# Three groups in work in the first routing, and new places for the parts of attention

### Which function is being tuned?

```python
x = x + 0.5 * ffn(layernorm(x))      # 8 experts, 2 of them per token, capacity 1280 rows each
x = x + attn(layernorm(x))           # gated delta rule, 8 heads of 32, then a dense MLP 256 -> 1024 -> 256
x = x + 0.5 * ffn(layernorm(x))      # the same experts again

# routing, in each ffn
logits = xf @ router_w.T             # (8192, 256) x (256, 8)
probs  = softmax(logits); topw, topi = top_k(probs, 2)

# recurrence, in attn, per sequence and head
Sg = exp(g_t) * S
S  = Sg + (b_t * k_t) outer (v_t - k_t @ Sg)
o_t = q_t @ S
```

### Which lines change?

In the first routing DVE no longer works through four groups in rounds (four times moments, then four times normalise and keep). In each turn it now takes the moments of one group, normalises the group before and keeps the logits of the group three back. PE transposes group g + 1 and then rates group g, where it transposed and rated the same group.

```diff
-                for t in range(GROUPS // U):
-                    for u in range(U):
-                        moments(t * U + u)
-                    for u in range(U):
-                        normal(t * U + u)
-                        if u > 0:
-                            keep(t * U + u - 1)
-                    keep(t * U + U - 1)
+                for g in range(GROUPS + 3):
+                    if g < GROUPS:
+                        moments(g)
+                    if 0 <= g - 1 < GROUPS:
+                        normal(g - 1)
+                    if 0 <= g - 3 < GROUPS:
+                        keep(g - 3)
...
             def pe():
-                for g in range(GROUPS):
+                def turn(g):
                     u, pair = g % U, g % 3
                     nc.tensor.wait_ge(xn_ready, g + 1)
                     need(nc.tensor, xt_ready, g - 2)
...
                     t.then_inc(turned, 1)
+
+                def rate(g):
+                    u = g % U
                     nc.tensor.wait_ge(xt_ready, g + 1)
                     need(nc.tensor, logit_kept, g - 1)
...
                     m.then_inc(logit_mm, 1)
+
+                turn(0)
+                for g in range(GROUPS):
+                    if g + 1 < GROUPS:
+                        turn(g + 1)
+                    rate(g)
```

In attention no instruction is added or left out; numbers of places change on PE, ACT and DVE. Most of PE's are a renumbering by one or three. What changes PE's order around the chain of chunks is this (back1's products, and the first dense layer of the MLP in back2, L894):

```diff
                     for ch in range(NC):
-                        yield (7, 12, 14, 18)[ch]
+                        yield (8, 13, 17, 21)[ch]
...
-                        yield (10, 12, 16, 18)[ch]
+                        yield (11, 15, 19, 21)[ch]
...
                             if f % 2 == 0:
-                                yield (11, 11, 11, 13)[2 * k2 + f // 2]
+                                yield (12, 12, 14, 16)[2 * k2 + f // 2]
```

So the state products of chunk 1 now stand ahead of the third pair of MLP columns, and the update product of chunk 1 behind it. On ACT the copy of the last chunk moves from 13 to 16, most of the parts of back2 and front move one place forward; on DVE the updates of the state, the polynomial of the decay (chain) and rows of the solve move by up to five places:

```diff
 # ACT, back1: the four copies L993
-                        yield (10, 13, 13, 13)[ch]
+                        yield (9, 13, 13, 16)[ch]
...
 # DVE, chain
-                        yield (6, 22, 22, 22, 22, 24, 24)[(15 - k) // 2]
+                        yield (6, 19, 19, 19, 19, 24, 24)[(15 - k) // 2]
...
 # DVE, solve
-                        yield (8, 8, 8, 8, 17, 17, 21, 21, 26, 8, 8, 8, 18, 18, 23, 23, 8, 8, 8, 8, 17, 17, 21, 21, 26, 8, 8, 8, 8, 16)[j - 1]
+                        yield (8, 8, 8, 8, 17, 17, 22, 22, 23, 8, 8, 8, 18, 18, 25, 25, 8, 8, 8, 8, 17, 17, 22, 22, 23, 8, 8, 8, 8, 16)[j - 1]
...
 # DVE, back1: the four updates of the state
-                        yield (9, 13, 15, 20)[ch]
+                        yield (9, 12, 15, 21)[ch]
...
 # DVE, back2: the two halves of the MLP's activation
-                        yield (12, 19)[k2]
+                        yield (13, 20)[k2]
```

More of the change, by code:

```diff
@@ L776, in head @@
                 def head(n):
-                    yield 20
+                    yield 23
                     pe_.wait_ge(h_ready, n + 1)
                     turned(h, 4, h_turned, hT_ready, n + 1)
-                    yield 23
+                    yield 26
                     pe_.wait_ge(hT_ready, n + 1)
@@ L797, in front @@
                         freed[no] = (silu, 2 * n + i + 1)
-                    yield 6
+                    yield 7
                     sums = bank[:, 0, 16:16 + 3 * H]
@@ L808, in front @@
                     freed[0] = (dc_ready, n + 1)
-                    yield 15
+                    yield 18
                     pe_.wait_ge(qg_ready, n + 1)
                     turned(flat(qg), 3, qg_turned, qgT_ready, n + 1)
-                    yield 17
+                    yield 20
                     pe_.wait_ge(tq_ready, n + 1)
@@ L832, in back1 @@
                     freed[4] = (W_ready, n + 1)
-                    yield 4
+                    yield 5
                     pe_.wait_ge(kvg_ready, 3 * n + 2)
@@ L862, in back1 @@
                     freed[5] = (us_ready, 4 * (n + 1))
-                    yield 18
+                    yield 21
                     pe_.wait_ge(Bc_ready, n + 1)
@@ L881, in back2 @@
                     freed[7] = (x1a_ready, n + 1)
-                    yield 8
+                    yield 9
                     pe_.wait_ge(h2_ready, n + 1)
@@ L899, in back2 @@
                             if f % 2 == 0:
-                                yield (19, 19, 21, 22)[f // 2]
+                                yield (22, 22, 24, 25)[f // 2]
                             if f == 0:
@@ L909, in route @@
                 def route(n):
-                    yield 5
+                    yield 6
                     pe_.wait_ge(xn2_ready, n + 1)
                     turned(xn2[n % 2], 1, xn2_turned, xn2T_ready, n + 1)
-                    yield 9
+                    yield 10
                     pe_.wait_ge(xn2T_ready, n + 1)
@@ L943, in chain @@
                     z = chain4[:, 1, :]
-                    yield 1
+                    yield 0
                     sc.wait_ge(ba_copied, B * (g + 1))
@@ L947, in chain @@
                     sc.activation(nbeta4[g % 2][:, :, :], ba4[g % 2][:, :, 0:H], ACT.Tanh, scale=0.5).then_inc(tanh_beta, 1)
-                    yield 5
+                    yield 4
                     sc.wait_ge(z_in, g + 1)
@@ L954, in front @@
                     for i, (no, mm) in enumerate(((3, qk_mm), (2, vg_mm))):
-                        yield (2, 6)[i]
+                        yield (2, 5)[i]
                         sc.wait_ge(mm, n + 1)
@@ L976, in blocks @@
                     b, q = n % B, n % 2
-                    yield 0
+                    yield 1
                     sc.wait_ge(TT_ready, n // B + 1)
@@ L984, in back1 @@
                 def back1(n):
-                    yield 7
+                    yield 6
                     sc.wait_ge(W_mm, n + 1)
@@ L1003, in back2 @@
                     sc.activation(flat(ogT), bank[:, 4, 0:KD * P], ACT.Copy).then_inc(ogT_ready, 1)
-                    yield 4
+                    yield 3
                     need(sc, x1a_ready, n)
                     sc.activation(xa[:, :], x1[n % XRING][:, :], ACT.Identity, bias=nrm[n % XRING][:, 2:3], scale=nrm[n % XRING][:, 0:1]).then_inc(xa_ready, 1)
-                    yield 4
+                    yield 3
                     sc.wait_ge(x1a_ready, n + 1)
                     sc.activation(junk[:, :], x1a[:, :], ACT.Square, accum_out=sq_sum[:, :]).then_inc(square_b, 1)
-                    yield 8
+                    yield 7
                     sc.wait_ge(rms_b, n + 1)
@@ L1013, in back2 @@
                     sc.activation(h2[:, :], x1a[:, :], ACT.Copy, scale=rstd_b[:, :]).then_inc(h2_ready, 1)
-                    yield 11
+                    yield 10
                     sc.wait_ge(h2_turned, n + 1)
@@ L1026, in route @@
                 def route(n):
-                    yield 9
+                    yield 8
                     sc.wait_ge(xn2_turned, n + 1)
@@ L1075, in chain @@
                     own(v.scalar_tensor_tensor(p_, p_, 2.0, y_, ALU.mult, ALU.add))
-                    yield 29
+                    yield 24
                     v.wait_ge(tanh_beta, g + 1)
@@ L1111, in front @@
                     v.tensor_tensor(nw[u][:, :, :], kq[:, 0, :, :], over_hd(gamma[u][:, 0:H]), ALU.mult).then_inc(nw_ready, 1)
-                    yield 30
+                    yield 29
                     gram = bank[:, 0, :].rearrange("p (h m i) -> p h m i", h=H, m=2)
@@ L1150, in back1 @@
                         x.then_inc(S_ready, 1)
-                    yield 20
+                    yield 21
                     v.wait_ge(o_square, n + 1)
                     v.tensor_reduce(ro[:, :], os_[:, :].rearrange("p (h k) -> p h k", k=HD), AX.X, ALU.add).then_inc(ro_sum, 1)
-                    yield 25
+                    yield 26
                     o3 = og[:, :].rearrange("p (h k) -> p h k", k=HD)
```

### Where does the old version spend its time?

The page is one execution under the profiler, slowest core; times in us unless marked ns, Lnnn a source line. Parts: engine busy times, 40 slices in busy tenths (PEclk is TensorE's granted clock), DMA queues, the critical chain, the costliest instruction groups (busy, mean ns, idle before and its releaser), DMA issues. The chain is left out here.

```text
span 3746.0 us, 93097 instructions
## 1 busy us (share of the span) xinstructions
PE 3262.7 (87%) x37968; PEld 2851.4 (76%) x37968; DVE 2513.2 (67%) x5660; ACT 1380.7 (37%) x3060; POOL 1659.5 (44%) x1797
## 2 busy tenths in 40 slices
PE   5416999999976799999999999999881599999999
PEld 4314999999973477777777777777771389999998
DVE  3278566666534888888888787887637866666664
ACT  1004333333322344444544444444430343333333
POOL 1200555555425655555555555554212045555552
PEclk9999999999986799999999999999995699999999
DMA  4320322232210000000000000000001023222221
GB/s 146 112 100 1 76 67 63 63 67 64 52 27 11 8 19 15 20 19 19 20 19 19 15 19 19 18 14 14 15 16 35 0 68 67 64 63 65 66 52 24
DMA packets 106215, 153.73 MB, mean 41 GB/s; under 512 B 11456, under 2 KB 91968, under 8 KB 105536
## 3 DMA queue, kind: packets, MB, share of 16 engines
q1 hardware_dynamic: 66192, 97.02, 7.9%
q0 software_dynamic: 30720, 41.96, 6.9%
q10 hardware_dynamic: 8880, 8.78, 0.7%
HBM read 101.20 MB, written 54.92 MB: 42 GB/s over the span
## 5 line engine op out<-in xcount | busy, mean ns | idle before, releaser
L580 DVE TENSOR_TENSOR act_low<-th,act 128x512 fp32r<-128x512 f32 x320 | 388.1, 1213 | 223.3 <-ACT act L557 223.3
L557 ACT ACTIVATE act<-th 128x512 fp32r<-128x512 f32 x320 | 202.1, 632 | 625.8 <-DVE th L577 625.8
L586 POOL DMA_INDIRECT d<-tmp_xn,source x160 | 187.8, 1174 | 425.8 <-POOLq L470 360.4
L482 PE MATMUL bank<-dT,wg 128*128 128x256 f32 x1280 | 370.0, 289 | 2.8 <-DVE dT_low L564 2.8
L482 PE MATMUL bank<-dT,wg_low 128*128 128x256 f32 x1280 | 363.3, 284 | 0.0
L482 PE MATMUL bank<-dT_low,wu 128*128 128x256 f32 x1280 | 363.2, 284 | 0.0
L482 PE MATMUL bank<-dT,wu 128*128 128x256 f32 x1280 | 363.2, 284 | 0.0
L482 PE MATMUL bank<-dT_low,wg 128*128 128x256 f32 x1280 | 363.1, 284 | 0.0
L482 PE MATMUL bank<-dT,wu_low 128*128 128x256 f32 x1280 | 363.1, 284 | 0.0
L482 PE MATMUL bank<-wd,act 128*128 128x256 f32 x1280 | 362.4, 283 | 0.2
L482 PE MATMUL bank<-wd_low,act 128*128 128x256 f32 x1280 | 362.2, 283 | 0.0
(11 more groups left out here) (242 smaller groups left out, 8762.9 us busy)
## 6 DMA issues: line engine op xcount, KB each, us to landing
stage<-in_wg SPq DMA_DIRECT2D x16, 1024.0 KB, 5.0
stage<-in_wu SPq DMA_DIRECT2D x16, 1024.0 KB, 5.0
stage<-in_wd SPq DMA_DIRECT2D x16, 1024.0 KB, 5.2
x<-in_x SPq DMA_DIRECT2D x16, 512.0 KB, 5.8
tmp_xn<-xn ACTq DMA_DIRECT2D x16, 512.0 KB, 5.4
x<-tmp_x SPq DMA_DIRECT2D x64, 128.0 KB, 2.0
out<-x SPq DMA_DIRECT2D x64, 128.0 KB, 2.0
tmp_xn<-xn SPq DMA_DIRECT2D x64, 128.0 KB, 2.4
```

The lines of the kernel that those rows point to most:

```text
L482: m = nc.tensor.matmul(out, left[x].bitcast(F32R), right[y].bitcast(F32R), start=first and n == 0, stop=last and n == 2)
L557: nc.scalar.activation(act_[par][0][:, 2 * r:2 * r + 2, :].rearrange("p f w -> p (f w)").bitcast(F32R), th[q][:, :], ACT.Copy).then_inc(ac ...
L580: v.tensor_tensor(rest.bitcast(F32R), th[q][:, :], lead, ALU.subtract).then_inc(act_ready, 1)
L586: nc.gpsimd.indirect_dma_start(out=d[n % 2][:, s, :], out_offset=None, in_=self.dram["xn"][:, :], in_offset=bass.IndirectOffsetOnAxis(ap=s ...
```

### How fast was the old version?

| | before |
|---|---|
| time, median of 3 | 3746.32 us |
| profiled execution, its own time | 3747.84 us |
| its span | 3746.0 us |
| PE busy | 3262.7 us (87%) |
| PEld busy | 2851.4 us (76%) |
| DVE busy | 2513.2 us (67%) |
| ACT busy | 1380.7 us (37%) |
| POOL busy | 1659.5 us (44%) |

### What did the forecast say?

It took the first routing as bound by a chain of PE, ACT and DVE, then by PE, and attention by PE: 3746 - 44 (routing) - 14 (attention) = 3688 us, with 8 chances in 10 between 3666 and 3708 us.

### Did it help?

Faster: a run takes 1.2% less time than it did.

The kernel after takes 3702.41 us (median of 4 runs, 3701.4 to 3706.0) against 3746.61 us before (4 runs): a ratio of 0.9882, 95% interval 0.9865 to 0.9899. The change makes it 44 us faster.

The account below looks back on a forecast made before the run.

Parts of the forecast that it names:

- 44 us from the routing: First routing: ends at 105 us instead of 148.8 us, 44 us sooner, and this gain reaches the end.
- 14 us from attention: Attention: a hidden weight-load wait wins up to 19 us, taken as 14 us since DVE may give some back.
- What binds the routing is the chain of PE, ACT and DVE, not an engine: First routing before the change: nothing is full; PE stands 1.18 us per group for ACT, 8.38 us between rounds for DVE.
- 25.1 us of gaps: First routing: PE's later three waits for DVE, between rounds of four groups, cost 25.1 us and go.
- PE is then the limit at 1.95 + 3.58 = 5.5 us per group, 16 groups 88 us: First routing after the change: transpose 1.95 us plus rating 3.58 us on PE set the pace, 88 us for 16 groups.
- The rest shifts with it: After the first routing: all that follows begins behind the barrier, so the 44 us reach the end.
- Putting the third MLP pair between chunk 1's products hides a wait of 0.3 us per tile, up to 19 us; I take 14 us: Attention on PE: hides one of two weight-load waits for ACT's copy per tile, 0.3 x 64 = 19 us at most.
- the forecast's view: Attention on PE: each weight-load wait of 0.3 us per tile counts in full, up to 19 us.
- DVE is reordered and may give some of it back: Attention: DVE, busy 161.54 of 200 us, may return part of the 19 us, so 14 us is taken.
- DVE's or ACT's new order delays the updates of the state, 0.9 us in each tile: Attention, strongest way to slower: PE stands 0.9 us more in 64 tiles, 58 us, giving 3760 us; slower had chance 0.03.

### Why was the prediction right in the sum and wrong in attention?

The main cause of the result is the first routing: it ends 52.1 us sooner (the choice of experts begins at 128.6 us for 180.7), and with the new routing alone the kernel took 3695.3 us against 3748.7 before in the same session. In it PE no longer waits for DVE between rounds of groups, nor for ACT's copy within a group. Attention's new places work against it: with them the time from the first to the second choice of experts is 2638.1 us for 2631.7. The prediction had 44 us from the routing and 14 us from attention, 3688 us; measured were 3702.4 us. The range of 3666 to 3708 us holds it, but the two terms missed in opposite directions: the routing gave 8 us more than its term, and attention cost 6 us where 14 were to be gained. That the sum came so near is in part luck; with attention's miss alone it would have been 3688 + 14 + 6 = 3708 us, the upper end of the range.

- "What binds the routing is the chain of PE, ACT and DVE, not an engine": right. The change takes away the gaps between rounds of four groups and 3.5 us at the start (DVE's order), and PE's wait for ACT's copy in each group (PE's order). The first transpose began at 14.6 us, where 15 was forecast. With DVE's order alone the choice began at 151.8 us: 28.9 us for DVE's part, where 25.1 us of gaps and 3.5 us at the start add up to 28.6, and 23.5 us for what PE's order adds.
- "PE is then the limit at 1.95 + 3.58 = 5.5 us per group, 16 groups 88 us": the mechanism was right, the size off by 0.5 us per group. The forecast added the durations of the transposes and of the product with the router, whose records overlap. From start to start a group is 1.74 + 3.27 = 5.01 us, 16 of them 80 us, and those 8 us are nearly all of the gap between 44 and 52. The trace of the kernel before had shown the overlap already: a product with the router of 3.58 us began at 62.56, and the next transpose at 66.00, 3.44 us later. The Trainium skill, Perfetto Trace Analysis, Tensor Engine Instruction (MATMUL, LD_WEIGHTS), says that the profiler estimates a matmul's end, so that its duration is "a model, not a measurement"; the rows of the kernel after agree (3.42 us long, 3.27 us to the next start).
- "The rest shifts with it": right. From the second choice to the end it took 933.6 us before and 933.7 after.
- "Putting the third MLP pair between chunk 1's products hides a wait of 0.3 us per tile, up to 19 us; I take 14 us": this is the step that failed, in size and in sign. The 0.3 us were a wait of the weight load for ACT's copy of chunk 1, and the matmuls lost 0.10 of them (0.63 against 0.53 us from the second state product to the next start; what stands behind it changed too, so the 0.10 us need not be the wait's alone). For that the reorder cut a run of twelve MLP products (24 matmul records) into eight and four, and the cut costs 0.20 us: four products cost 1.09 us behind another kind of product and 0.89 us (2.87 - 1.98) when they continue a run. The net is a loss of 0.1 us in every step. With PE's old order in attention put back into the full change all the 0.3 us waits returned, 66 in 33 steps, and still the kernel took 3700.4 us, 4 us less by the ratio to before, not the 19 us more that the forecast's view would give.
- "DVE is reordered and may give some of it back": what was given back beside PE's own loss was given back by ACT, which the sum did not look at. DVE's new places cost nothing that the times show: they stay in the kernel with the two costs undone, which is no slower than the one with the new routing alone (3693.8 and 3695.3 us). The change moves a tanh of ba, the first instruction of the decay's chain on ACT, ahead of the four copies to Y. There it waits for DVE's copy of ba, the result of one of PE's last products of the step. It held ACT for 1.7 us in every fourth step while the four copies behind it were ready, ogT (ACT's copy of the attention output for the product with w_o) came late, and PE lost 0.46 us (2.08 + 1.06 against 1.72 + 0.96 us for the v and gate product and w_o). With this one swap on ACT undone, that wait of PE was gone and the kernel took 3698.6 us, 6 us less by the ratio. The Trainium skill, Perfetto Trace Analysis, in the same section, calls ACT's queue strict FIFO; the trace agrees, since the ready copies started only behind the waiting tanh.
- "DVE's or ACT's new order delays the updates of the state, 0.9 us in each tile": this way to slower did not come. The steps grew from 24.32 to 24.46 us in the mean.

With both costs undone (PE's old order in attention, and the tanh behind the copies to Y again) the kernel took 3693.8 us, which is not distinguishable from the 3695.3 us of the new routing alone. The times of the two single undoings lie within their intervals of the full change; that they are real rests on the start times in the traces, where 0.1 us stands in every step and 0.46 us in every fourth, and each is gone when its own edit is undone. Added over some 55 steps that is 5 + 6 us, against 6.4 us of measured loss between the two choices of experts and 2.3 us by which that measure moves between two kernels with the same attention. Part of the difference is that PE's small 32x32 products (the updates of the state and the output) took 1.89 us per step in the kernel after and 1.95 before; they hold stops of about 1 us that the profile ties to no engine, and with both costs undone they took 2.01 us and gave half of the step's gain back. What moves them is open.

### What carries over to other kernels?

Where several engines pass one group along and none is full, put each engine one group ahead of its consumer: here DVE's rotation was worth 28.9 us and PE's transpose one group ahead another 23.5 us, of a phase of 149 us. Take the cost of matmuls from the start of one group to the start of the next, never from their durations or their busy share, and do not price a weight load's wait as time of the matmuls: here 0.3 us of the one went with 0.10 us of the other. When an instruction moves to the front of an in-order engine, ask first whether its input is there at that time, and what stands ready behind it.

### What did the runs show of the hardware?

- A wait of 0.3 us of a weight load went with 0.10 us for the matmul stream: 0.63 us from start to start where the wait stood, 0.53 us where it did not, with 66 such waits or 33 in 33 steps.
- Cutting a run of fp32 matmuls 128x128 in two cost 0.20 us per cut: 24 records took 2.87 us in one run, and 1.98 + 1.09 us in two, in every one of 40 steps.
- An instruction of ACT that waits holds the ready ones behind it: the tanh waited 1.66 us for DVE, and the copies to Y started at 1981.02 us, behind it; with the order swapped they started ahead of DVE's ba, and PE's 0.46 us in every fourth step were gone.
- Between small 32x32 matmuls PE stood for up to 1.0 us, and its weight loads up to 1.2 us, for no semaphore that the profile names (kernel with both costs undone). The 88 such stops in seven traces, over 0.4 us from start to start, all end 2.2 to 2.9 us after a 16 KB packet of queue q8 starts, whose kind the page gives as instruction. The cause is not tested.
